# An eight-core two-layer window-similarity kernel: squares taken a whole tile ahead by ScalarE, and the row sums split into three bf16 products

## The chip, the cores and the metric

The kernel runs on the 8 cores of one Trainium2 chip. Each core has its own slab of 132 channels of one image and works without talking to the others. The metric is the device time of the slowest core in microseconds, 999.77 as the median of three runs (999.09 to 1000.07).

## What is computed

x has the shape (2, 256, 256, 384), f32. The same layer is applied twice, with a group norm (32 groups of 12 channels) in front:

```
def layer(x):                       # x: B, H, W, C
    g = group_norm(x, 32 groups, eps=1e-5)
    s     = box_sum(g, axis=W, width 5)
    num   = box_sum(s * s, axis=C, width 20)
    d     = box_sum(box_sum(g * g, axis=W, width 5), axis=C, width 20)
    norm  = number of columns in the window at this w
    return x + nan_to_num(num / (d * norm), nan=1.0)
```

## The kernel before, in words

**Tiles.** The columns w lie in the 128 partitions (two halves of 128). A tile holds 16 rows of the image: 32 segments (row, half) of 132 channels, 2112 KB. There are 16 tiles, 8 slots for them, and 4 blocks of 4 rows (8 segments) in a tile: 64 blocks in each layer, counted q = 0 to 127 over both. The opening loads all 16 tiles for the statistics (`measure`, L613, on VectorE), and the last 8 stay for the first half of layer 0. The others are loaded again when a tile is done and stored. SyncE issues all of the transfers in one order written by hand (L224 to L270): store, wait for the store, wait for the statistics, load the tile eight visits on.

**A block.** In the columns' direction the sum is a product with a band matrix, with the data as the stationary operand. TensorE works through four stages for each block, in this order: `squares_summed(q+1)` (t_ps, L515, f32), `den_summed(q)` (den_ps, L559, 24 bf16 products from three parts), `rows_summed(q+1)` (s_ps, L539, f32), `num_summed(q)` (num_ps, L576, f32). An f32 product is two records in the trace.
- GpSimd: `cut_low(q+1)` (L306), `centre(q+3)` (L287: rows less the mean of their channel group, into `centred`), `add_ratio(q)` (L298: the result into the tile). All three read SBUF twice and write it.
- ScalarE: `take_t(q+1)` (L364: the bf16 top of t_ps), `logs(q)` (L413) and `powers(q)` (L419) for the reciprocal of den_ps, `squares(q+2)` (L354: square of `centred`, in two halves), `take_s(q+1)` (L372: square of s_ps with the mean taken out by the bias).
- VectorE: in layer 0 `whole_den(q)` (L718), in both layers `cut_mid(q+1)` (L733), `approach(q)` (L689), `refine(q)` (L698), `weigh(q)` (L711). Each of the four main ones reads PSUM and one tile in SBUF. In layer 0 there are also `whole_num` (L723) and the statistics of the new tile (L613), 10 groups of 12 channels a visit.

**Who waits for whom.** t_ps, s_ps, den_ps and num_ps have one buffer each. T (squares_summed) of a block waits for the block's squares and for `cut_mid` of the block before, `den_summed` waits for `cut_low` and for `refine` of the block before, `rows_summed` for `take_s` of the block before, `num_summed` for `take_s` and for `weigh` of the block before. ScalarE's `logs` waits for `den_summed` (in layer 0 for `whole_den` after it). GpSimd's `cut_low` waits for `cut_mid`, `add_ratio` for `weigh`. Engines work in their written order.

**Between the layers** the statistics are joined, the means and deviations pass through a short chain over TensorE, ScalarE and VectorE (`finish_sums`, `finish_logs`, `finish`), and dummy products (`warm_up`, L469) keep TensorE working.

Of the kernel before, what the change touches and what calls it, by code (L numbers as in the profile page):

```python
# [23 lines left out]
P = 128  # L24
# [19 lines left out]
SLOTS = 8  # L44
# [11 lines left out]
def top_half(tile):  # L56

    return tile.bitcast(BF16).rearrange("p (n two) -> p n two", two=2)[:, :, 1]


def similarity_layers_kernel(nc, x, bands_w, bands_c, shares, out):
# [16 lines left out]
    assert TILES == 2 * SLOTS and HALVES == 2 and part_start[-1] == BLOCKS  # L78
# [11 lines left out]
    with ExitStack() as ctx:  # L90
# [7 lines left out]
        centred = [sb(f"centred{i}", [P, BSEG, P]) for i in range(2)]  # L98
        square = [sb(f"square{i}", [P, BSEG, P]) for i in range(2)]
# [15 lines left out]
        band_b = sb("band_b", [P, sum(OUT)], BF16)  # L115
        identity = sb("identity", [P, P])
# [43 lines left out]
        rows_squared = sem("rows_squared")  # L160
        t_summed = sem("t_summed")
# [26 lines left out]

        def counted_half(q, halved, b):

            return counted(q, halved) - (1 - b if q in halved else 0)
# [5 lines left out]
        def landed(tile, n):  # L197

            return tile_landed[tile % SLOTS], 16 * (n - (tile % SLOTS >= SLOTS - HALVED and n > 1))

# [23 lines left out]
        with nc.Block() as block:  # L224

            @block.sync
            def _(sp):
# [14 lines left out]
                sp.dma_start(band_c[:], bands_c).then_inc(consts_landed, 16)  # L242
                for layer in range(LAYERS):
                    source = (x, kept)[layer]
                    for v in range(layer * TILES, (layer + 1) * TILES):
                        s = tile_of(v) % SLOTS
                        first_half = v % TILES < SLOTS
                        if layer == 0 and not first_half:
                            break
                        last = v == LAYERS * TILES - 1  # L250
                        if last:
                            for e in range(BLOCKS):
                                for part in pieces(v * BLOCKS + e, LAST):
# [3 lines left out]
                                                 ).then_inc(tile_stored[s], 16)  # L257
                            continue
# [3 lines left out]
                        if first_half:  # L262
                            sp.wait_ge(tile_stored[s], 16 * (layer + 1))
# [4 lines left out]
                for s in range(SLOTS):  # L268
                    final = tile_of(LAYERS * TILES - 1) % SLOTS
                    sp.wait_ge(tile_stored[s], 16 * (3 + BLOCKS * (s == final)))  # L270

            @block.gpsimd
            def _(pool):
                def centre(q):
# [35 lines left out]
                for layer in range(LAYERS):  # L310
# [5 lines left out]
                    for q in range(start, end):  # L316
                        if q + 1 < end:
                            cut_low(q + 1)
                        if q + 3 < end:
                            centre(q + 3)  # L320
                        add_ratio(q)

            @block.scalar
            def _(act):
# [3 lines left out]
                def keep_extra(t):  # L328

                    if t < WHOLE:  # L330
                        act.wait_ge(*landed(t, t // SLOTS + 1))
# [92 lines left out]
                for layer in range(LAYERS):  # L424
# [14 lines left out]
                    for q in range(start, end):  # L439
# [423 lines left out]
```

## Time and profile before

| | us |
|---|---|
| median of three runs | 999.77 |
| the profiled execution | 998.74 |
| its span on the slowest core (core 4) | 996.9 |
| spans of the eight cores | 995.4 to 996.9 |
| TensorE matmul busy | 870.1 (87%) |
| TensorE weight load busy | 855.2 (86%) |
| GpSimd busy | 799.3 (80%) |
| VectorE busy | 781.2 (78%) |
| ScalarE busy | 704.9 (71%) |

The span is the time from the first to the last instruction of a core, and 1.8 us of the profiled execution lie outside it. The shares are averages over the opening (to about 118 us), layer 0 (to about 557), and layer 1 (from about 570 to the end), and say little on one stage. The granted TensorE clock is 0.9 or more of full speed in every slice of the page. Matmul records overlap their successors by the pipeline, so the length of a stage on TensorE is read from the start of its first record to the start of the next stage's.

### The profile page before, as it was taken

The page shows a single profiled execution, that of the slowest core. Times are in us where ns is not written, and L with a number is a line of the kernel's source. Part 1 is how long each engine was busy: PE and PEld are TensorE (multiplying, and loading weights), DVE is VectorE, ACT ScalarE, POOL GpSimd, SP SyncE. Part 2 cuts the span into 40 slices and gives each one's busy share as a digit, 9 for nine tenths or more (in the row PEclk, how much of TensorE's full clock was granted, in tenths as well). Part 3 has the DMA queues.
Part 4 walks back from the last instruction along what each step waited for, and adds up shares of the span by engine and source line. Part 5 has one row for each costly group of instructions (what it writes and reads, how often), then busy time and mean ns, then how long its engine had stood idle before and what let it go on. Part 6 is the DMA issues. An engine that isn't in the chain of part 4 may idle for free.

```text
span 996.9 us, 22512 instructions; the slowest of 8 cores (995.4 to 996.9 us)
## 1 busy us (share of the span) xinstructions
PE 870.1 (87%) x9266; PEld 855.2 (86%) x9266; DVE 781.2 (78%) x1083; ACT 704.9 (71%) x1177; POOL 799.3 (80%) x394
## 2 busy tenths in 40 slices
PE   0000499999999999999999899999999999999997
PEld 0000289999999999999999599999999999999997
DVE  4889768999999999999999867666667666676666
ACT  0000188888888888888887288888888888888885
POOL 0000179999999999999998499999999999999996
PEclk9999999999999999999999999999999999999999
DMA  9999302444444442000000004444434442211114
GB/s 290 344 338 338 107 2 88 145 144 146 153 149 164 162 164 88 2 2 2 2 2 2 1 2 176 173 176 151 162 144 179 156 173 88 88 70 70 71 66 164
DMA packets 9462, 123.27 MB, mean 124 GB/s; under 512 B 1168, under 2 KB 1424, under 8 KB 2192
## 3 DMA queue, kind: packets, MB, share of 16 engines
q1 hardware_dynamic: 9360, 121.82, 34.3%
q8 instruction: 74, 1.21, 0.5%
q14 instruction: 28, 0.23, 0.1%
HBM read 69.92 MB, written 51.90 MB: 122 GB/s over the span
## 4 chain that ended last, share of the span: by engine, by line
PE 79%; DVE 9%; DMA 8%; SPq 2%; ACT 1%; issue 1%; another core or an unknown queue 0%; POOL 0%; POOLq 0%; ACTq 0%; DVEq 0%
PE s_ps L539 21%; PE t_ps L515 21%; PE num_ps L576 21%; PE den_ps L559 14%; DMA tile<-x_dram 5%; DMA band_c<-bands_c_dram 4%; DVE stats L613 2%; DVE den_ps L689 1%; DVE shared L698 1%; DVE shared L711 1%; DVE mid L733 1%; PE t_ps L469 1%; PE num_ps L462 1%; SPq L241 1%; SPq L239 1%
## 5 line engine op out<-in xcount | busy, mean ns | idle before, releaser
L287 POOL TENSOR_TENSOR centred<-tile,mean_row 128x1024 f32<-128x1024 f32 (+3 forms) x130 | 294.6, 2268 | 125.1 <-DVE mean_row L649 125.1
L298 POOL TENSOR_TENSOR tile<-tile,shared 128x960 f32<-128x960 f32 (+1 forms) x129 | 272.1, 2110 | 32.5 <-DVE shared L711 32.5
L306 POOL TENSOR_TENSOR low<-mid 128x1024 bf16<-128x1024 f32 (+3 forms) x131 | 242.7, 1854 | 37.2 <-DVE mid L733 37.1
L539 PE MATMUL s_ps<-band_w,tile 128*128 128x130 f32 (+1 forms) x2048 | 256.1, 278 | 0.0
L515 PE MATMUL t_ps<-band_w,square 128*128 128x130 f32 (+1 forms) x2048 | 250.8, 275 | 1.6 <-DVE mid L733 1.6
L576 PE MATMUL num_ps<-band_c,sT 128*128 128x120 f32 (+1 forms) x2048 | 249.5, 275 | 0.0
L364 ACT ACTIVATE top<-t_ps,rvar_col 128x512 bf16<-128x512 f32 (+1 forms) x256 | 175.6, 687 | 96.3 <-PE t_ps L515 78.5
L576 PEld LDWEIGHTS num_ps<-band_c,sT 128*128 128x128 f32 (+1 forms) x2048 | 240.1, 193 | 0.1
L515 PEld LDWEIGHTS t_ps<-band_w,square 128*128 128x128 f32 (+1 forms) x2048 | 237.6, 187 | 2.7 <-DVE mid L733 1.8
L539 PEld LDWEIGHTS s_ps<-band_w,tile 128*128 128x128 f32 (+1 forms) x2048 | 237.2, 187 | 0.0
L733 DVE SCALAR_TENSOR_TENSOR mid<-t_ps,rvar_col,top 128x1024 f32<-128x1024 f32 (+3 forms) x131 | 164.7, 1258 | 92.5 <-ACT top L364 90.6
L613 DVE BATCH_NORM_STATS2 stats<-tile 128x6 f32<-128x384 f32 (+3 forms) x357 | 166.7, 522 | 24.6 <-DMA tile<-x_dram 24.6
L689 DVE SCALAR_TENSOR_TENSOR den_ps<-den_ps,shared 128x960 f32<-128x960 f32 (+1 forms) x129 | 143.1, 1109 | 52.6 <-ACT shared L419 51.3
L413 ACT ACTIVATE shared<-den_ps 128x480 f32<-128x480 f32 (+1 forms) x254 | 131.6, 549 | 56.4 <-DVE den_ps L718 56.4
L559 PE MATMUL den_ps<-band_b,top 128*128 128x120 bf16 (+1 forms) x1024 | 161.9, 214 | 3.5 <-DVE shared L698 2.9
L559 PE MATMUL den_ps<-band_b,low 128*128 128x120 bf16 (+1 forms) x1024 | 161.9, 214 | 0.0
L559 PE MATMUL den_ps<-band_b,mid 128*128 128x120 bf16 (+1 forms) x1024 | 161.7, 214 | 0.0
L372 ACT ACTIVATE sT<-s_ps,less_col,rstd_col 128x1024 f32<-128x1024 f32 (+1 forms) x128 | 153.4, 1199 | 0.4 <-PE s_ps L539 0.4
L711 DVE SCALAR_TENSOR_TENSOR shared<-num_ps,shared 128x960 f32<-128x960 f32 (+1 forms) x129 | 141.8, 1100 | 9.5 <-DVE num_ps L723 0.8
L698 DVE SCALAR_TENSOR_TENSOR shared<-den_ps,shared 128x960 f32<-128x960 f32 (+1 forms) x129 | 141.8, 1100 | 4.3
L354 ACT ACTIVATE square<-centred 128x512 f32<-128x512 f32 (+1 forms) x256 | 143.1, 610 | 2.2 <-POOL centred L287 2.2
L419 ACT ACTIVATE shared<-shared 128x480 f32<-128x480 f32 (+1 forms) x254 | 133.6, 580 | 0.0
(59 smaller groups left out, 393.0 us busy)
## 6 DMA issues: line engine op xcount, KB each, us to landing
tile<-x_dram SPq DMA_DIRECT2D x23, 2112.0 KB, 29.4
out_dram<-tile SPq DMA_DIRECT2D x15, 2112.0 KB, 7.1
first_layer_out<-tile SPq DMA_DIRECT2D x8, 2112.0 KB, 15.5
tile<-first_layer_out SPq DMA_DIRECT2D x8, 2112.0 KB, 9.7
tile<-x_dram SPq DMA_DIRECT2D x2, 1056.0 KB, 44.9
out_dram<-tile SPq DMA_DIRECT2D x3, 528.0 KB, 3.2
out_dram<-tile SPq DMA_DIRECT2D x2, 264.0 KB, 2.1
band_w<-bands_w_dram SPq DMA_DIRECT2D x1, 512.0 KB, 43.8
```

What stands on the lines that cost most here:

```text
L287: nc.gpsimd.tensor_tensor(centred[q % 2][:, segs, 0:n], rows[:, segs, 0:n], mean_row[:, 0:n].unsqueeze(1).to_broadcast([P, count, n]), ALU ...
L298: nc.gpsimd.tensor_tensor(rows[:, segs, 0:n], rows[:, segs, 0:n], ratio[:, segs, :], ALU.subtract).then_inc(rows_out, 1)
L306: nc.gpsimd.tensor_tensor(low[q % 2][0:n, bank], mid[q % 2][0:n, bank], top_half(mid[q % 2][0:n, :])[:, bank], ALU.subtract).then_inc(low_ ...
L364: nc.scalar.activation(top[q % 2][0:n, bank], t_ps[0:n, bank], ACT.Copy, scale=rvar_col[0:n, :]).then_inc(t_taken, 1)
L372: nc.scalar.activation(sT[q % 2][0:n, :], s_ps[0:n, :], ACT.Square, bias=less_col[0:n, :], scale=rstd_col[0:n, :]).then_inc(s_taken, 1)
L515: last = nc.tensor.matmul(t_ps[0:n, into:into + WN], square[q % 2][:, (2 * b + r) * HALVES + j, 0:n], band_w[:, 1, j, at:at + WN], start=( ...
L539: last = nc.tensor.matmul(s_ps[0:n, into:into + WN], rows[:, (2 * b + r) * HALVES + j, 0:n], band_w[:, 0, j, at:at + WN], start=(r == 0 an ...
L559: last = nc.tensor.matmul(den_ps[:, b * BANK + s * m:b * BANK + (s + 1) * m], part, band_b[0:n, at:at + m], start=(s == 0 and i == 0), sto ...
L576: last = nc.tensor.matmul(num_ps[:, b * BANK + s * m:b * BANK + (s + 1) * m], sT[q % 2][0:n, pixels], band_c[0:n, at:at + m], start=(s == ...
L613: last = nc.vector.bn_stats(stats[:, k, column * 6:(column + 1) * 6], tile[:, :, CG * k:CG * (k + 1)])
L689: nc.vector.scalar_tensor_tensor(sums, sums, TINY, guess, ALU.add, ALU.mult).then_inc(near_done, 1)
L733: nc.vector.scalar_tensor_tensor(mid[q % 2][0:n, bank], t_ps[0:n, bank], rvar_col[0:n, :], top[q % 2][0:n, bank], ALU.mult, ALU.subtract). ...
```

## The change

- The tiles lose a slot (8 to 7). The freed memory holds two whole-tile buffers `square` and the parts `rows_mid` and `rows_low`. `centred` is gone. The loads and stores follow the new count: 9 tiles a layer are fetched again, not 8.
- `centre` (GpSimd) and `squares` (ScalarE, now in place) are done for the first two tiles (visits) of each layer only, 8 blocks of 64. For the others ScalarE's new `tile_squares(q)` works a whole visit ahead: for each channel group k of 12 it squares (mean - x) over the 32 segments of the tile, 384 elements, with the mean as a bias from a column of `mean_row`. A tile has 11 such groups in layer 0 and 10 in layer 1, dealt over the four blocks of the visit before as 2, 3, 3, 3 and 2, 3, 2, 3; they stand where `squares(q+2)` stood, between `powers(q)` and `take_s(q+1)`. The last three are issued in the block after which TensorE starts on the tile, and every T of a tile waits for all of the tile's groups.
- `rows_summed` of the blocks q = 11, 13, ..., 63 (27 blocks) and q = 67 to 127 (61 blocks) uses three bf16 parts of the rows (24 products of 130 columns) in place of 8 f32 products: the top half word, the top half word of `rows_mid`, and `rows_low`. `rows_mid` is cut three blocks ahead, in layer 0 by GpSimd, in layer 1 by VectorE after `weigh(q)`; `rows_low` is cut two blocks ahead by GpSimd. In layer 1 this begins while `centre` still runs.
- VectorE makes a bf16 copy of the band matrix once.

```diff
-SLOTS = 8
+SLOTS = 7
+CENTRED_VISITS = 2
...
+def top_half_rows(rows):
+    return rows.bitcast(BF16).rearrange("p s (c two) -> p s c two", two=2)[:, :, :, 1]
...
-        centred = [sb(f"centred{i}", [P, BSEG, P]) for i in range(2)]
-        square = [sb(f"square{i}", [P, BSEG, P]) for i in range(2)]
+        square = [sb(f"square{i}", [P, SEGS, P]) for i in range(2)]
+        rows_mid = [sb(f"rows_mid{i}", [P, BSEG, P]) for i in range(2)]
+        rows_low = [sb(f"rows_low{i}", [P, BSEG, P], BF16) for i in range(2)]
...
+        band_wb = sb("band_wb", [P, HALVES, W], BF16)
...
+        def square_groups(layer):
+            return -(-IN[layer] // CG)
+        def wait_squared(engine, q, b):
+            visit, e = divmod(q, BLOCKS)
+            layer, v = divmod(visit, TILES)
+            if v < CENTRED_VISITS:
+                engine.wait_ge(rows_squared, 2 * (layer * CENTRED_VISITS * BLOCKS + v * BLOCKS + e) + b + 1)
+            else:
+                engine.wait_ge(tile_squared, sum(square_groups(u // TILES) for u in range(visit + 1)
+                                                 if u % TILES >= CENTRED_VISITS))
+        def squares_of(q, layer):
+            visit, e = divmod(q + 1, BLOCKS)
+            target = visit + 1
+            if visit // TILES != layer or target // TILES != layer or target % TILES < CENTRED_VISITS:
+                return target, range(0)
+            n = square_groups(layer)
+            return target, range(n * e // BLOCKS, n * (e + 1) // BLOCKS)
...
+        def in_thirds(q):
+            if q < NBLOCK:
+                return q % 2 == 1 and q >= CENTRED_VISITS * BLOCKS + 2
+            return q >= NBLOCK + 3
+        def thirds_until(q):
+            return sum(in_thirds(p) for p in range(q + 1))
+        split_blocks = [q for q in range(LAYERS * NBLOCK) if in_thirds(q)]
...
-                    if e == 0 and visit % TILES >= SLOTS:
-                        pool.wait_ge(*landed(tile_of(visit), 3 + layer))
-                    if q >= 2:
-                        pool.wait_ge(rows_squared, 2 * (q - 1))
+                    if layer == 1:
+                        pool.wait_ge(t_summed, 2 * NBLOCK)
                     n = IN[layer]
                     for part in pieces(q, FIRST):
                         segs = slice(part.start * PSEG, part.stop * PSEG)
                         count = segs.stop - segs.start
-                        nc.gpsimd.tensor_tensor(centred[q % 2][:, segs, 0:n], rows[:, segs, 0:n],
+                        into = square[visit % 2][:, e * BSEG + segs.start:e * BSEG + segs.stop, 0:n]
+                        nc.gpsimd.tensor_tensor(into, rows[:, segs, 0:n],
                                                 mean_row[:, 0:n].unsqueeze(1).to_broadcast([P, count, n]),
                                                 ALU.subtract).then_inc(rows_centred, 1)
+                def cut_rows_mid(q):
+                    visit, e = divmod(q, BLOCKS)
+                    k = thirds_until(q) - 1
+                    rows = place(q)[1][:, :, 0:P]
+                    if visit % TILES >= SLOTS:
+                        pool.wait_ge(*fetched(visit))
+                    if k >= 2:
+                        pool.wait_ge(s_summed, split_blocks[k - 2] + 1)
+                    nc.gpsimd.tensor_tensor(rows_mid[k % 2][:], rows, top_half_rows(rows), ALU.subtract
+                                            ).then_inc(rows_mid_cut, 1)
+                def cut_rows_low(q):
+                    k = thirds_until(q) - 1
+                    pool.wait_ge(rows_mid_cut, k + 1)
+                    n = IN[q // NBLOCK]
+                    mid_rows = rows_mid[k % 2][:, :, 0:n]
+                    nc.gpsimd.tensor_tensor(rows_low[k % 2][:, :, 0:n], mid_rows, top_half_rows(mid_rows), ALU.subtract
+                                            ).then_inc(rows_low_cut, 1)
...
-                        if q + 3 < end:
+                        if q + 3 < start + CENTRED_VISITS * BLOCKS:
                             centre(q + 3)
+                        if layer == 0 and q + 3 < end and in_thirds(q + 3):
+                            cut_rows_mid(q + 3)
+                        if q + 2 < end and in_thirds(q + 2):
+                            cut_rows_low(q + 2)
                         add_ratio(q)
...
-                    if q >= 2:
-                        act.wait_ge(t_summed, 2 * (q - 1))
+                    visit, e = divmod(q, BLOCKS)
                     for b in range(2):
-                        act.wait_ge(rows_centred, counted_half(q, FIRST, b))
-                        half = slice(b * PSEG, (b + 1) * PSEG)
-                        nc.scalar.activation(square[q % 2][:, half, 0:n], centred[q % 2][:, half, 0:n], ACT.Square
-                                             ).then_inc(rows_squared, 1)
+                        act.wait_ge(rows_centred, centred_half(q, b))
+                        part = square[visit % 2][:, e * BSEG + b * PSEG:e * BSEG + (b + 1) * PSEG, 0:n]
+                        nc.scalar.activation(part, part, ACT.Square).then_inc(rows_squared, 1)
+                def tile_squares(q):
+                    layer = q // NBLOCK
+                    visit, groups = squares_of(q, layer)
+                    if len(groups):
+                        if visit % TILES >= SLOTS:
+                            act.wait_ge(*fetched(visit))
+                        act.wait_ge(t_summed, 2 * BLOCKS * (visit - 1))
+                        rows = tiles[tile_of(visit) % SLOTS]
+                        for k in groups:
+                            c = slice(CG * k, min(CG * (k + 1), IN[layer]))
+                            nc.scalar.activation(square[visit % 2][:, :, c], rows[:, :, c], ACT.Square, scale=-1.0,
+                                                 bias=mean_row[:, CG * k:CG * k + 1]).then_inc(tile_squared, 1)
...
-                        if q + 2 < end:
+                        if q + 2 < start + CENTRED_VISITS * BLOCKS:
                             squares(q + 2)
+                        tile_squares(q)
...
-                        pe.wait_ge(rows_squared, 2 * q + b + 1)
+                        wait_squared(pe, q, b)
...
-                                                        square[q % 2][:, (2 * b + r) * HALVES + j, 0:n],
+                                                        square[visit % 2][:, e * BSEG + (2 * b + r) * HALVES + j, 0:n],
...
+                    if in_thirds(q):
+                        pe.wait_ge(constants_set, 2)
+                        pe.wait_ge(rows_low_cut, thirds_until(q))
...
-                                last = nc.tensor.matmul(s_ps[0:n, into:into + WN],
-                                                        rows[:, (2 * b + r) * HALVES + j, 0:n],
-                                                        band_w[:, 0, j, at:at + WN], start=(r == 0 and j == 0),
-                                                        stop=(r == 1 and j == HALVES - 1), skip_group_check=True)
+                                seg = (2 * b + r) * HALVES + j
+                                if in_thirds(q):
+                                    k, band = (thirds_until(q) - 1) % 2, band_wb[:, j, at:at + WN]
+                                    parts = (top_half_rows(rows[:, :, 0:P])[:, seg],
+                                             top_half_rows(rows_mid[k][:])[:, seg], rows_low[k][:, seg, :])
+                                else:
+                                    parts, band = (rows[:, seg, 0:n],), band_w[:, 0, j, at:at + WN]
+                                height = P if in_thirds(q) else n
+                                for i, part in enumerate(parts):
+                                    last = nc.tensor.matmul(s_ps[0:height, into:into + WN], part, band,
+                                                            start=(r == 0 and j == 0 and i == 0),
+                                                            stop=(r == 1 and j == HALVES - 1 and i == len(parts) - 1),
+                                                            skip_group_check=True)
                     last.then_inc(s_summed, 1)
...
+                def cut_rows_mid(q):
+                    visit, e = divmod(q, BLOCKS)
+                    k = thirds_until(q) - 1
+                    rows = place(q)[1][:, :, 0:IN[1]]
+                    if visit % TILES >= SLOTS:
+                        dve.wait_ge(*fetched(visit))
+                    if k >= 2:
+                        dve.wait_ge(s_summed, split_blocks[k - 2] + 1)
+                    nc.vector.tensor_tensor(rows_mid[k % 2][:, :, 0:IN[1]], rows, top_half_rows(rows), ALU.subtract
+                                            ).then_inc(rows_mid_cut, 1)
...
+                        nc.vector.tensor_copy(band_wb[:], band_w[:, 0, :, :]).then_inc(constants_set, 1)
...
+                        if layer == 1 and q + 3 < end and in_thirds(q + 3):
+                            cut_rows_mid(q + 3)
```

Left out are the moved buffers' semaphores, the bookkeeping of SyncE (its store and load order is the same, with `again = TILES - SLOTS` = 9 tiles replaced), and the waits renamed from `landed` to `arrived` and `fetched`.

## Rows read from the trace of the kernel before

**Rows 1.** The page, part 1: busy time, share of the span and instructions of each engine
```profile
PE 870.1 (87%) x9266; PEld 855.2 (86%) x9266; DVE 781.2 (78%) x1083; ACT 704.9 (71%) x1177; POOL 799.3 (80%) x394
```

**Rows 2.** Timeline of TensorE in layer 0: start us, us, engine, line, instruction, count
```profile
306.07 2.01 PE L539 MATMUL s_ps<-band_w,tile 128*128 128x130 f32 x16
307.92 1.94 PE L576 MATMUL num_ps<-band_c,sT 128*128 128x120 f32 x16
309.69 1.96 PE L515 MATMUL t_ps<-band_w,square 128*128 128x130 f32 x16
311.49 0.22 PE L559 MATMUL den_ps<-band_b,top 128*128 128x120 bf16 x1
...
312.69 0.22 PE L559 MATMUL den_ps<-band_b,low 128*128 128x120 bf16 x1
```

**Rows 3.** Timeline of TensorE in layer 1
```profile
702.39 2.00 PE L539 MATMUL s_ps<-band_w,tile 128*120 128x130 f32 x16
...
705.99 1.95 PE L515 MATMUL t_ps<-band_w,square 128*120 128x130 f32 x16
708.92 1.99 PE L539 MATMUL s_ps<-band_w,tile 128*120 128x130 f32 x16
```

**Rows 4.** Timeline of VectorE in layer 0; in brackets idle time before and its releaser
```profile
306.27 0.18 DVE L718 TENSOR_TENSOR den_ps<-den_ps,extra_addden 128x16 f32<-128x16 f32 x1 [0.31 <-PE den_ps L559]
```

**Rows 5.** Timeline of ScalarE in layer 0
```profile
306.49 1.03 ACT L413 ACTIVATE shared<-den_ps 128x480 f32<-128x480 f32 x2 [0.79 <-DVE den_ps L718]
...
308.39 1.15 ACT L354 ACTIVATE square<-centred 128x512 f32<-128x512 f32 x2
...
310.86 1.52 ACT L364 ACTIVATE top<-t_ps,rvar_col 128x512 bf16<-128x512 f32 x2 [0.22 <-PE t_ps L515]
```

**Rows 6.** Groups of instructions by line and form, whole span: busy us, mean ns of one
```profile
L354 ACT ACTIVATE square<-centred 128x512 f32<-128x512 f32 x128 | 73.5, 628 | 1.2 <-POOL centred L287 1.2
L336 ACT ACTIVATE shared<-tile 128x64 f32<-128x64 f32 x16 | 4.2, 260 | 103.7 <-DMA tile<-x_dram 103.7
L430 ACT ACTIVATE shared<-shared,extra_scale 128x1024 f32<-128x1024 f32 x1 | 1.2, 1240 | 1.7 <-DVE extra_scale L635 1.7
L681 DVE TENSOR_TENSOR extra_addnum<-shared,extra_addnum 128x512 f32<-128x512 f32 x1 | 0.7, 683 | 0.0
```

**Rows 7.** Timeline of GpSimd in layer 1
```profile
703.61 1.89 POOL L306 TENSOR_TENSOR low<-mid 120x1024 bf16<-120x1024 f32 x1 [0.47 <-DVE mid L733]
705.46 2.23 POOL L287 TENSOR_TENSOR centred<-tile,mean_row 128x960 f32<-128x960 f32 x1
707.66 2.02 POOL L298 TENSOR_TENSOR tile<-tile,shared 128x864 f32<-128x864 f32 x1
```

**Rows 8.** Timeline of VectorE in layer 1
```profile
706.32 1.06 DVE L711 SCALAR_TENSOR_TENSOR shared<-num_ps,shared 128x864 f32<-128x864 f32 x1
708.78 1.28 DVE L733 SCALAR_TENSOR_TENSOR mid<-t_ps,rvar_col,top 120x1024 f32<-120x1024 f32 x1 [1.41 <-ACT top L364]
```

**Rows 9.** Timeline of ScalarE in layer 1
```profile
703.92 1.08 ACT L354 ACTIVATE square<-centred 128x480 f32<-128x480 f32 x2
...
707.15 1.51 ACT L364 ACTIVATE top<-t_ps,rvar_col 120x512 bf16<-120x512 f32 x2 [1.05 <-PE t_ps L515]
```

**Rows 10.** Timeline of VectorE in two places, alone and beside GpSimd
```profile
100.44 0.16 DVE L627 COPY stats<-lane_mv 128x11 f32<-128x11 f32 x1
...
121.51 2.40 DVE L635 TENSOR_SCALAR extra_scale<-share_col,mean_row,rstd_row 128x3 f32<-128x3 f32 x1
...
546.99 1.43 DVE L627 COPY stats<-lane_mv 128x11 f32<-128x11 f32 x1
```

**Rows 11.** Timeline of GpSimd at the same two places
```profile
119.06 4.82 POOL L287 TENSOR_TENSOR centred<-tile,mean_row 128x512 f32<-128x512 f32 x3 [118.62 <-DVE mean_row L649]
...
546.17 2.22 POOL L298 TENSOR_TENSOR tile<-tile,shared 128x960 f32<-128x960 f32 x1 [2.57 <-DVE shared L711]
```

**Rows 12.** Timeline of VectorE in the opening, one tile of 16
```profile
69.22 5.15 DVE L613 BATCH_NORM_STATS2 stats<-tile 128x6 f32<-128x384 f32 x11 [1.25 <-DMA tile<-x_dram]
```

More of the change, by code:

```diff
@@ L77, in similarity_layers_kernel @@
     part_start = [sum(LAST_PARTS[:i]) for i in range(len(LAST_PARTS) + 1)]
-    assert TILES == 2 * SLOTS and HALVES == 2 and part_start[-1] == BLOCKS
+    assert TILES < 3 * SLOTS and HALVES == 2 and part_start[-1] == BLOCKS
     assert COLUMNS == TILES - 1 + len(LAST_PARTS)
@@ L160, in similarity_layers_kernel @@
         rows_squared = sem("rows_squared")
+        tile_squared = sem("tile_squared")
+        rows_mid_cut = sem("rows_mid_cut")
+        rows_low_cut = sem("rows_low_cut")
         t_summed = sem("t_summed")
@@ L187, in counted, with centred_half @@
             return q + 1 + sum(p <= q for p in halved)
+        def centred_half(q, b):
+            layer = q // NBLOCK
+            before = layer * (CENTRED_VISITS * BLOCKS + 1)
+            return before + q - layer * NBLOCK + 2 - (1 - b if q in FIRST else 0)
         def counted_half(q, halved, b):
@@ L195, in pieces, with arrived, fetched @@
             return [slice(0, 1), slice(1, 2)] if q in halved else [slice(0, 2)]
-        def landed(tile, n):
-            return tile_landed[tile % SLOTS], 16 * (n - (tile % SLOTS >= SLOTS - HALVED and n > 1))
+        arrivals = [t % SLOTS for t in range(WHOLE)] + [
+            tile_of(layer * TILES + v) % SLOTS for layer in range(LAYERS) for v in range(SLOTS, TILES)]
+        def arrived(i):
+            return tile_landed[arrivals[i]], 16 * arrivals[:i + 1].count(arrivals[i])
+        def fetched(visit):
+            layer, v = divmod(visit, TILES)
+            return arrived(WHOLE + layer * (TILES - SLOTS) + v - SLOTS)
+        def square_groups(layer):
+            return -(-IN[layer] // CG)
+        def wait_squared(engine, q, b):
+            visit, e = divmod(q, BLOCKS)
+            layer, v = divmod(visit, TILES)
+            if v < CENTRED_VISITS:
[17 more added lines that the diff above has]
+        split_blocks = [q for q in range(LAYERS * NBLOCK) if in_thirds(q)]
         def both_banks(ps, layer):
@@ L242, in _ @@
                 sp.dma_start(band_c[:], bands_c).then_inc(consts_landed, 16)
+                stored = [0] * SLOTS
                 for layer in range(LAYERS):
                     source = (x, kept)[layer]
+                    again = TILES - SLOTS
                     for v in range(layer * TILES, (layer + 1) * TILES):
                         s = tile_of(v) % SLOTS
-                        first_half = v % TILES < SLOTS
-                        if layer == 0 and not first_half:
+                        replaced = v % TILES < again
+                        if layer == 0 and not replaced:
                             break
@@ L257, in _ @@
                                                  ).then_inc(tile_stored[s], 16)
+                                    stored[s] += 1
                             continue
@@ L261, in _ @@
                         sp.dma_start(rows_of(target, tile_of(v)), tiles[s][:]).then_inc(tile_stored[s], 16)
-                        if first_half:
-                            sp.wait_ge(tile_stored[s], 16 * (layer + 1))
+                        stored[s] += 1
+                        if replaced:
+                            sp.wait_ge(tile_stored[s], 16 * stored[s])
                             if layer == 0:
@@ L268, in _ @@
                 for s in range(SLOTS):
-                    final = tile_of(LAYERS * TILES - 1) % SLOTS
-                    sp.wait_ge(tile_stored[s], 16 * (3 + BLOCKS * (s == final)))
+                    sp.wait_ge(tile_stored[s], 16 * stored[s])
             @block.gpsimd
@@ L330, in keep_extra @@
                     if t < WHOLE:
-                        act.wait_ge(*landed(t, t // SLOTS + 1))
+                        act.wait_ge(*arrived(t))
                     else:
@@ L530, in rows_summed @@
                     if e == 0 and visit % TILES >= SLOTS:
-                        pe.wait_ge(*landed(tile_of(visit), 3 + q // NBLOCK))
+                        pe.wait_ge(*fetched(visit))
+                    if in_thirds(q):
+                        pe.wait_ge(constants_set, 2)
+                        pe.wait_ge(rows_low_cut, thirds_until(q))
                     if q >= 1:
@@ L735, in cut_mid @@
                                                        ).then_inc(mid_cut, 1)
+                def cut_rows_mid(q):
+                    visit, e = divmod(q, BLOCKS)
+                    k = thirds_until(q) - 1
[6 more added lines that the diff above has]
+                                            ).then_inc(rows_mid_cut, 1)
                 def share(visit, e, late):
@@ L760, in _ @@
                     if t < WHOLE:
-                        dve.wait_ge(*landed(t, t // SLOTS + 1))
+                        dve.wait_ge(*arrived(t))
                     else:
```

1 line of the change is left out of this document (added).

## The prediction

> **What bounds the kernel now.** I read the page first: no engine is above 87% [rows 1], which as an average over opening, two layers and a join bounds nothing. So I went to the timelines of one block in each layer. In layer 0 TensorE's four stages stand end to start: S (rows_summed) 306.07 to 307.92 is 1.85 us, N (num_summed) 1.77, T (squares_summed) 1.80, and D (den_summed) 24 products at (312.69 - 311.49) / 23 = 52 ns, 1.25. Together 6.67 us a block with no gap [rows 2]. In layer 1 a block is 708.92 - 702.39 = 6.53 [rows 3]. TensorE is the bound in both. The others have little room. VectorE in layer 0 idles 0.31 us a block [rows 4], ScalarE 0.79 + 0.22 = 1.01 in layer 0 [rows 5] and 1.05 in layer 1 [rows 9]. GpSimd in layer 1 works 1.85 + 2.20 (start to start) + 2.02 = 6.07 of 6.53 [rows 7]. VectorE in layer 1 has its gap between the end of weigh (706.32 + 1.06 = 707.38) and the next cut_mid at 708.78: 1.40 us [rows 8].
>
> **Part 1, TensorE, S in three bf16 parts.** D costs 52 ns a product with 120 columns. In layer 1, with 108 columns, (708.92 - 705.99 - 1.80) / 24 = 47 ns [rows 2, 3]. So 12 columns are 5 ns, and 130 columns 57 ns: S becomes 24 x 57 = 1.37 us from 1.84, less 0.47. I take 0.46. If the change of data type costs at each end, at worst 0.40; the three-part D has the same strided middle part and the same loads, so I know of no more. Alone: 27 blocks x 0.46 = -12.4 in layer 0, 61 x 0.46 = -28.1 in layer 1. Whether it reaches the end depends on the rest.
>
> **Part 2, ScalarE, squares by group.** A group is 384 elements with a bias pointer. From 260 ns (64 elements) and 628 (512) an element costs 0.82 ns, so 384 cost 523. The 1024-element row with scale and bias pointers took 1240 where this line gives 1047, so a pointer is 0.10, and the group 0.62 [rows 6]. The 64-element row reads runs of 2 elements, so runs of 12 should cost nothing extra. Pairs overlap by 0.11 (2 x 0.628 against 1.15) [rows 5], so start to start is 0.51. Three groups last 2 x 0.51 + 0.62 = 1.64. In the last block before a new tile they start where squares start now, 308.39, and end at 310.03; with 0.1 for the semaphore T can start at 310.13. It started at 309.69, and would with the shorter S at 309.23. All of T waits for all groups, so TensorE stands 0.90 us once a tile, for 13 tiles (visits 3 to 15), and 0.44 for visit 2, where S is still f32: **+12.1**. Behind that wait stand D, S and N of the block, so nothing covers it. It gives back what part 1 brings in layer 0. In layer 1 the groups end at 703.92 + 1.64 = 705.56, T may start at 705.66 and would at 705.99 - 0.46 = 705.53 [rows 3, 9]: 0.13 once a tile, if TensorE is the bound there at all.
> ScalarE's throughput: 11 x 0.51 against 8 x 0.52 a tile is +0.36 a block of its 1.01 idle, fine. In blocks 3 to 5 of a layer it does both kinds of squares: +1.0, +1.5, +1.5 against 1.01 idle. That is 1.0 over, in layer 0 between 0 (buffers cover it) and 1.0. I take **+1.0**. Layer 0 together: -12.4 + 12.1 + 1.0 = **+0.7** (-2 to +4).
>
> **Part 3, GpSimd in layer 0.** centre goes (2.35 at 1024 elements), and in every second block rows_mid comes, in the others rows_low. A pair of blocks needs twice cut_low 1.85 and add_ratio 2.25 (2.02 scaled from 864 to 960), rows_low 1.85 (cut_low's form) and rows_mid 1.85 to 2.35: at most 12.4 of 12.9 [rows 7]. It fits: 0. VectorE needs 6.67 - 0.31 = 6.36 a block [rows 4], which lags 0.15 in a short block and catches up in the long one: 0 to +0.1 a pair, in the range.
>
> **Part 4, VectorE and GpSimd in layer 1.** VectorE gets rows_mid: 960 elements, two inputs in SBUF. Such an instruction with 512 took 683 ns with GpSimd idle [rows 6]; 864 elements with one input in PSUM took 1.06 [rows 8]; so 960 take about 1.16, of which 1.0 reads. The gap is 1.40 - 0.46 = 0.94 in the shorter block, and the 0.2 that misses is covered, as the next cut_mid may be 2 us late before T waits. By time alone it is free. But is it free beside GpSimd? A copy of 11 elements takes 0.16 us alone and 1.43 beside add_ratio, and ends at 548.42, where add_ratio ends at 548.39; a 3-element scale takes 2.40 and ends at 123.91, where the three centre end at 123.88 [rows 10, 11]. So there are VectorE instructions that GpSimd's shut out whole, until the running one ends, and they get in between two of GpSimd's. The four main ones, with PSUM and one SBUF input, are not held: 706.32 ran its 1.06 beside centre [rows 7, 8]. No row has two whole SBUF inputs beside GpSimd. The copies and scales that were held read only SBUF, as rows_mid does, so I put it with them, the nearest rows, and let it hold GpSimd out in turn. Then a block costs the sum: cut_low 1.85 + rows_low 1.75 (960 elements) + add_ratio 2.02 + rows_mid's reading 1.0 = 6.62. The copy got in some 0.1 before GpSimd's recorded end and a semaphore costs about as much again, so between 6.45 and 6.85, and I take 6.58: +0.05 on 57 blocks = **+2.6** (-5 to +18). GpSimd is then the bound and part 1's 28 us are gone. In four blocks (65 to 68) centre still runs: 6.58 + 2.20 = 8.78, 4 x 2.25 = 9.0, less about 1 that the buffers hold: **+8** (6 to 10).
> The rule that speaks against this edit is in the Trainium skill, "SBUF — State Buffer", section Who interferes with whom: a VectorE instruction with two SBUF inputs contends with a GpSimd one that reads SBUF, and the later blocks until the first finishes. By it the sum is mine; without it the layer 1 terms are those of the first rival.
>
> **Part 5, the rest.** One slot less: in the opening VectorE measures a tile in 5.2 us and waits 1.25 for the next to land, so a slot is free 5.2 us after its tile landed, with six more transfers queued, and they never stop [rows 12]; the constants are queued behind the last tile as before. SyncE's one more store and load a layer have over five visits of 26 us. All 0. If the cover went, it would be up to 6 us in the opening. The bf16 copy of the band (some 0.5) falls where VectorE waits for ScalarE's top: 0 to +0.5.
>
> **Sum.** 998.74 (the profiled execution, 1.0 below the median) + 0.7 + 2.6 + 8 = **1010.0**. Its own range, from the bounds: 999 to 1028.
>
> **Rivals.**
> (A) rows_mid does not contend with GpSimd. For it: the four main instructions also read SBUF and run free, and only copies and scales are seen held. Then layer 1 runs at 6.53 - 0.46 + 0.13 / 4 = 6.10: 57 x -0.43 = -24.5. The four early blocks cost GpSimd 1.85 + 2.20 + 1.75 + 2.02 = 7.82, 4 x 1.29 = +5.2, less 1 for the buffers. 998.74 + 0.7 - 24.5 + 4.2 = **979**. Chance 0.26. It ends on the faster side, and the sign turns where layer 1's block falls under 6.53 - 8.7 / 57 = 6.38.
> (B) They contend, but only for the inner part of each, so that starts and ends hide and a block is 6.30: 57 x -0.23 = -13, early blocks +7: **993**. Against it: the held copy shows only 0.1 hidden. Chance 0.12, of it 0.03 within 0.2%.
> (C) Strided runs do cost ScalarE: at 0.8 us a group three of them end 0.87 later, 14 times in layer 0: +12 on top, **1022**. The point from which ScalarE binds layer 1 is (6.58 - 4.49) / 2.5 = 0.84, with 4.49 its other work (5.48 - 0.99). Against it the 260 ns row. Chance 0.10, slower.
> (D) All that my sum holds: 0.52, of it 0.50 slower and 0.02 within 0.2%.
>
> **How the numbers follow.** 0.2% (2 us) is about what a measurement can tell from no change. Faster: A 0.26 + B 0.09 less nothing from the others, and I give 0.01 of A to no change: 0.34. Same: 0.03 + 0.02 + 0.01 = 0.06. Slower: 0.50 + 0.10 = 0.60. The time is that of D, the likeliest. The range must reach A, so 977 to 1023; left out are the lower half of A's spread and the top of C and D.
>
> **What would show it.** In layer 1: rows_mid at more than 1.3 us on average, ending with a GpSimd instruction or holding add_ratio's start, GpSimd with no idle time, TensorE waiting for rows_low or cut_low or cut_mid, blocks of about 6.6 us. Blocks of 6.1 and rows_mid at 1.16 say A. In layer 0: one wait of T for the squares of a whole tile every four blocks, 0.9 us, S at 1.37 in every second block, groups of squares at 0.62. Wrong in the whole would be a layer 0 shorter by 10 us, an opening that ends later than 118, or an S that does not shrink.

## The result, and the profile after

The changed kernel takes 1010.09 us (median, 1009.10 to 1011.01) against 999.92, a ratio of 1.0103 [1.0086, 1.0121]: slower by 10 us. The forecast was 1010.0. The profiled execution took 1009.10, its slowest core is core 5 with a span of 1007.2. Runs in which the cores of a die ran slower at a lower granted clock are left out of the medians below. Page after, part 1, which answers to [rows 1]:

```profile
PE 849.2 (84%) x9970; PEld 824.3 (82%) x9970; DVE 896.3 (89%) x1145; ACT 734.0 (73%) x1247; POOL 807.5 (80%) x397
```

TensorE's busy time fell by 21 us and VectorE's rose by 115, while 61 new VectorE instructions of 1.16 us would be 71. The groups after say where the rest is (mean ns of one behind the busy time; rows_mid's 131.4 are more than the 115, as in these records an instruction begins a little before the one ahead of it ends):

```profile
L378 POOL TENSOR_TENSOR tile<-tile,shared 128x864 f32<-128x864 f32 x63 | 180.9, 2872 | 0.8 <-DVE shared L820 0.8
L449 ACT ACTIVATE square<-tile,mean_row 128x384 f32<-128x384 f32 x280 | 153.0, 608 | 0.0
L378 POOL TENSOR_TENSOR tile<-tile,shared 128x960 f32<-128x960 f32 x64 | 142.7, 2230 | 52.8 <-DVE shared L820 52.8
L854 DVE TENSOR_TENSOR rows_mid<-tile 128x960 f32<-128x960 f32 x61 | 131.4, 2155 | 0.0
L648 PE MATMUL s_ps<-band_wb,tile 128*128 128x130 bf16 x704 | 124.6, 220 | 19.4 <-POOL rows_low L368 14.8 <-issue 4.1
```

rows_mid takes 2.16 us, not 1.16, and add_ratio of layer 1 (864 elements) 2.87, where [rows 7] has 2.02; add_ratio of layer 0, with no rows_mid on VectorE beside it, is unchanged at 2.23. The last row has TensorE standing before S for GpSimd's rows_low. The timelines of one block in layer 1, GpSimd and then VectorE, answer to [rows 7] and [rows 8]:

```profile
743.04 1.89 POOL L386 TENSOR_TENSOR low<-mid 120x1024 bf16<-120x1024 f32 x1
744.89 1.79 POOL L368 TENSOR_TENSOR rows_low<-rows_mid 128x960 bf16<-128x960 f32 x1
746.64 2.95 POOL L378 TENSOR_TENSOR tile<-tile,shared 128x864 f32<-128x864 f32 x1
749.53 1.90 POOL L386 TENSOR_TENSOR low<-mid 120x1024 bf16<-120x1024 f32 x1
```

```profile
744.56 1.06 DVE L820 SCALAR_TENSOR_TENSOR shared<-num_ps,shared 128x864 f32<-128x864 f32 x1
745.54 2.16 DVE L854 TENSOR_TENSOR rows_mid<-tile 128x960 f32<-128x960 f32 x1
747.62 1.27 DVE L842 SCALAR_TENSOR_TENSOR mid<-t_ps,rvar_col,top 120x1024 f32<-120x1024 f32 x1
```

Read the two together. rows_mid is issued at 745.54, while rows_low runs; it ends at 747.70, 1.0 us after rows_low (746.68). add_ratio is recorded from 746.64 and lasts 0.93 us more than alone. So each waits for the other once, and GpSimd has no gap: 1.85 + 1.75 + 2.89 = 6.49 us from one cut_low to the next, where before TensorE set 6.53. The Trainium skill, "SBUF — State Buffer", section Who interferes with whom, has it that a VectorE instruction with two SBUF inputs contends with a GpSimd one that reads SBUF, by an exclusive lock. The trace agrees: rows_mid waits for what is left of rows_low, and then takes 0.93 us from add_ratio.

In layer 0 the timeline of TensorE has the lost time in front of T (products of den_summed and of the bf16 s are left out):

```profile
306.12 0.22 PE L668 MATMUL den_ps<-band_b,top 128*128 128x120 bf16 x1
...
307.38 0.22 PE L648 MATMUL s_ps<-band_wb,tile 128*128 128x130 bf16 x1
...
308.74 2.00 PE L685 MATMUL num_ps<-band_c,sT 128*128 128x120 f32 x16
311.36 2.02 PE L612 MATMUL t_ps<-band_w,square 128*128 128x130 f32 x16 [0.62 <-ACT square L449]
```

S is 308.74 - 307.38 = 1.36 us. N starts at 308.74, and in a block without the wait it takes 1.83 (322.52 to 324.35), so T could have started at 310.57 and stood 0.79 us. The waits are 14, one for each tile of layer 0 that is squared by groups. On ScalarE the reason (answers to [rows 5]):

```profile
307.80 1.03 ACT L508 ACTIVATE shared<-den_ps 128x480 f32<-128x480 f32 x2 [0.79 <-DVE den_ps L827]
308.72 1.10 ACT L514 ACTIVATE shared<-shared 128x480 f32<-128x480 f32 x2
309.70 1.51 ACT L449 ACTIVATE square<-tile,mean_row 128x384 f32<-128x384 f32 x3
```

The three groups end at 311.21, and T follows at 311.36. A group of 384 elements takes 608 ns. Layer 0 works on 128 channels, ten groups of 12 and one of 8, so the last of a tile has 256 elements and takes 504 ns:

```profile
L449 ACT ACTIVATE square<-tile,mean_row 128x256 f32<-128x256 f32 x14 | 7.0, 504 | 0.0
```

The Trainium skill, "ScalarE: Activation LUTs", section What ACT_TABLE_LOAD costs, has a bias pointer at some 93 ns and a formula that gives, as an estimate, 600 ns for 384 elements. The trace agrees with its 608.

Splitting the span at the product that turns the deviations (the last step before a layer's blocks) places the 10 us:

| slowest core | opening | layer 0 | layer 1 |
|---|---|---|---|
| before | 121.0 | 450.3 | 425.6 |
| after | 121.9 | 452.6 | 432.7 |

On the other cores layer 0 took up to 451.3 before (after, 452.6 to 452.8), and layer 1 425.6 before, 432.0 to 432.2 after on six cores. Cores 3 and 5 alone have 432.7; the last section comes back to them.

### The profile page after: what moved, and what is told of

Its sections match the earlier page's. It is cut to its first block, busy times and chain, and to the rows that moved or that the text cites. A ratio compares the mean times of both kernels' runs of the same rounds, so it can differ in the third digit from the quotient of the medians.

```text
span 1007.2 us, 24129 instructions; the slowest of 8 cores (1004.3 to 1007.2 us)
## 1 busy us (share of the span) xinstructions
PE 849.2 (84%) x9970; PEld 824.3 (82%) x9970; DVE 896.3 (89%) x1145; ACT 734.0 (73%) x1247; POOL 807.5 (80%) x397
## 4 chain that ended last, share of the span: by engine, by line
POOL 39%; PE 33%; DMA 9%; DVE 9%; ACT 7%; issue 2%; SPq 1%; POOLq 0%; ACTq 0%; DVEq 0%
POOL tile L378 17%; POOL low L386 11%; PE t_ps L612 11%; POOL rows_low L368 10%; PE num_ps L685 7%; PE den_ps L668 7%; PE s_ps L648 7%; DMA tile<-x_dram 6%; DMA band_c<-bands_c_dram 3%; DVE stats L722 2%; ACT square L449 2%; ACT shared L508 2%; ACT shared L514 1%; DVE den_ps L798 1%; DVE shared L807 1%
## 5 line engine op out<-in xcount | busy, mean ns | idle before, releaser
L378 POOL TENSOR_TENSOR tile<-tile,shared 128x960 f32<-128x960 f32 (+1 forms) x129 | 325.8, 2526 | 55.6 <-DVE shared L820 55.6
L612 PE MATMUL t_ps<-band_w,square 128*128 128x130 f32 (+1 forms) x2048 | 253.2, 276 | 10.7 <-ACT square L449 9.0
L685 PE MATMUL num_ps<-band_c,sT 128*128 128x120 f32 (+1 forms) x2048 | 254.2, 278 | 0.0
L368 POOL TENSOR_TENSOR rows_low<-rows_mid 128x960 bf16<-128x960 f32 (+1 forms) x88 | 162.7, 1849 | 0.0
L449 ACT ACTIVATE square<-tile,mean_row 128x384 f32<-128x384 f32 (+1 forms) x294 | 158.5, 603 | 0.0
L648 PE MATMUL s_ps<-band_wb,tile 128*128 128x130 bf16 x704 | 124.6, 220 | 19.4 <-POOL rows_low L368 14.8
L348 POOL TENSOR_TENSOR square<-tile,mean_row 128x1024 f32<-128x1024 f32 (+3 forms) x18 | 36.9, 2062 | 126.0 <-DVE mean_row L758 126.0
```

Source lines behind the costliest of these rows:

```text
L368: nc.gpsimd.tensor_tensor(rows_low[k % 2][:, :, 0:n], mid_rows, top_half_rows(mid_rows), ALU.subtract).then_inc(rows_low_cut, 1)
L378: nc.gpsimd.tensor_tensor(rows[:, segs, 0:n], rows[:, segs, 0:n], ratio[:, segs, :], ALU.subtract).then_inc(rows_out, 1)
L449: nc.scalar.activation(square[visit % 2][:, :, c], rows[:, :, c], ACT.Square, scale=-1.0, bias=mean_row[:, CG * k:CG * k + 1]).then_inc(ti ...
L612: last = nc.tensor.matmul(t_ps[0:n, into:into + WN], square[visit % 2][:, e * BSEG + (2 * b + r) * HALVES + j, 0:n], band_w[:, 1, j, at:at ...
L648: last = nc.tensor.matmul(s_ps[0:height, into:into + WN], part, band, start=(r == 0 and j == 0 and i == 0), stop=(r == 1 and j == HALVES - ...
L685: last = nc.tensor.matmul(num_ps[:, b * BANK + s * m:b * BANK + (s + 1) * m], sT[q % 2][0:n, pixels], band_c[0:n, at:at + m], start=(s == ...
```

## The experiments

The theory: VectorE's subtraction with two SBUF inputs and GpSimd's instructions shut each other out, which makes layer 1 cost GpSimd's sum plus 1 us; in layer 0 the squares of a tile end too late. The rival: VectorE is simply full in layer 1, and in layer 0 another engine would bind anyway. Each kernel is compared with the kernel before on its own chip.

**E1, one input.** VectorE's work stays, the second SBUF input goes:

```diff
-nc.vector.tensor_tensor(rows_mid[k % 2][:, :, 0:IN[1]], rows, top_half_rows(rows), ALU.subtract).then_inc(rows_mid_cut, 1)
+nc.vector.bn_stats(spare[:, 0:6], rows[:, 0:BSEG // 2, :])
+nc.vector.bn_stats(spare[:, 6:12], rows[:, BSEG // 2:BSEG, :]).then_inc(rows_mid_cut, 1)
```

> The changed kernel, but in layer 1 VectorE runs two statistics instructions of 480 elements over the same rows (one SBUF input each, some 1.2 us together) in place of the subtraction with two SBUF inputs (rows_mid keeps old contents, so the part for s is left out). Theory of shutting out (VectorE's two-input instruction and GpSimd's exclude each other): add_ratio goes back from 2.95 to 2.03 us, layer 1 runs at TensorE's 1.80 + 1.13 + 1.36 + 1.83 = 6.12 a block, 57 x -0.38 - 4 x 0.9 = -25, near 985 us. Rival (VectorE's queue is simply full, or GpSimd is slow for another reason): VectorE's work is unchanged, so the time stays within 3 us of 1010.

Measured: 985.42 us, 0.9870 [0.9854, 0.9887] of before. Timeline of VectorE in layer 1, then of GpSimd:

```profile
745.54 1.06 DVE L821 SCALAR_TENSOR_TENSOR shared<-num_ps,shared 128x864 f32<-128x864 f32 x1
746.51 0.65 DVE L855 BATCH_NORM_STATS2 spare<-tile 128x6 f32<-128x480 f32 x1
747.08 0.64 DVE L856 BATCH_NORM_STATS2 spare<-tile 128x6 f32<-128x480 f32 x1
747.64 1.27 DVE L843 SCALAR_TENSOR_TENSOR mid<-t_ps,rvar_col,top 120x1024 f32<-120x1024 f32 x1
```

```profile
746.67 2.03 POOL L379 TENSOR_TENSOR tile<-tile,shared 128x864 f32<-128x864 f32 x1 [0.17 <-DVE shared L821]
748.98 1.89 POOL L387 TENSOR_TENSOR low<-mid 120x1024 bf16<-120x1024 f32 x1 [0.28 <-DVE mid L843]
```

VectorE works just as long (1.13 us for both) right beside add_ratio, which is back at 2.03, and GpSimd idles 0.45 us a block. Layer 1 takes 410.5 us instead of 432.7, at TensorE's 6.12 a block (6.17 and 6.22 in two of four). The rival falls: VectorE's time was not it. The edit takes away the second SBUF input and also the write of 960 elements, but the write isn't what excludes GpSimd: cut_mid (L843) writes 1024 elements into SBUF with one input there, and runs its 1.27 beside the same add_ratio. What is left is the second SBUF input. Whether its form (every second half word) matters too is not tested.

**E2, half of the cut.** `half = slice(0, BSEG // 2)` on the three operands.

> The changed kernel, but the subtraction for rows_mid in layer 1 covers 480 of 960 elements (half of the part is left out). Theory: it holds GpSimd for 0.5 us, not 1.0; the sum 5.6 + 0.5 = 6.1 is then at TensorE's 6.12, so the block is 6.12 to 6.2 and the time 986 to 991, with add_ratio near 2.5 us. Rival (VectorE full): about the same fall, but add_ratio and the others keep 2.03 us.

Measured: 988.27 (one run, before 997.92). Groups of GpSimd, whole span:

```profile
L378 POOL TENSOR_TENSOR tile<-tile,shared 128x864 f32<-128x864 f32 x63 | 148.1, 2350 | 11.9 <-DVE shared L820 6.2
```

add_ratio is at 2.35, 0.32 over its own 2.03 for half the elements, against 0.84 for all. The expectation had it near 2.5. On core 7 the halved rows_mid starts at 743.76 and add_ratio at 743.92, so 0.16 of the 0.5 us fall into the gap that GpSimd now has. The 988 alone would also suit the rival; the 2.35 does not.

**E3, the cut twice.** One more `tensor_tensor` of the same operands into a spare tile in front.

> The changed kernel with the subtraction issued twice in layer 1 (the first into a spare tile). Theory: GpSimd is held for 0.93 us more a block: 6.50 + 0.93 = 7.43, 57 x 0.93 + 4 = +57, near 1067 us, more if a GpSimd instruction gets in between the two. Rival (no exclusion, VectorE's own time): 4.4 + 2 x 1.1 = 6.6 a block, near 1016.

Measured: 1145.75 (one run, before 997.92), 79 us over the theory's 1067. VectorE and GpSimd in layer 1:

```profile
803.38 1.59 DVE L855 TENSOR_TENSOR spare<-tile 128x960 f32<-128x960 f32 x1
804.89 2.97 DVE L856 TENSOR_TENSOR rows_mid<-tile 128x960 f32<-128x960 f32 x1
812.20 1.58 DVE L855 TENSOR_TENSOR spare<-tile 128x960 f32<-128x960 f32 x1
```

```profile
802.16 1.79 POOL L369 TENSOR_TENSOR rows_low<-rows_mid 128x960 bf16<-128x960 f32 x1
803.91 2.94 POOL L379 TENSOR_TENSOR tile<-tile,shared 128x864 f32<-128x864 f32 x1
809.14 1.89 POOL L387 TENSOR_TENSOR low<-mid 120x1024 bf16<-120x1024 f32 x1 [2.29 <-DVE mid L843]
```

The number is a miss, and the case that the expectation had as an aside decides: add_ratio gets in between the two cuts, and the second one waits it out (2.97 us, to 807.86, where add_ratio ended at 806.85). Now VectorE carries the waits and is the bound, at 812.20 - 803.38 = 8.82 us a block, and GpSimd idles 2.29 (the granted clock is 1.00 from 800 to 818 us). In these rows the two engines take turns, and neither goes first throughout.

**E4, s in parts in layer 0 only.** `in_thirds` returns False for q >= 64.

> The changed kernel with s in bf16 parts in layer 0 only. Theory: layer 1 goes back to 6.53 a block, bound by TensorE, as ScalarE's groups just end in time; layer 1 takes the 425.6 us of before instead of 432.7, so 1003 us; what is left over 999.9 is layer 0's +2.3 and the opening's +0.9. Rival (the squares by tile cost in layer 1 too): over 1006.

Measured: 1001.58, 1.0041 [1.0026, 1.0056]. Layer 0 takes 452.5 and layer 1 427.3 with TensorE at 6.53 a block. The 427.3 is core 2's alone; the other seven have 425.6 or 425.7, as before, and in the first 10 us of the layer (572 to 582) the granted clock was 0.83 on core 2 and 1.00 on the seven. So the tile squares cost layer 1 nothing while its S is f32, and the whole layer 0 part of the change, with 27 cheaper blocks in it, is a small loss.

**E5, the groups dealt otherwise.**

```diff
-return target, range(n * e // BLOCKS, n * (e + 1) // BLOCKS)
+cuts = [0, 4, 7, 10, 11] if n == 11 else [0, 3, 6, 8, 10]
+return target, range(cuts[e], cuts[e + 1])
```

> The changed kernel with a tile's groups of squares dealt 4, 3, 3, 1 over the four blocks (2 and 3 of 10 in layer 1: 3, 3, 2, 2), so that one group, not three, stands before a new tile in layer 0. Theory: the trace after shows T start 5.24 us after den_summed where TensorE alone needs 4.45, so 0.79 a tile is lost for 13 tiles, and less for one; with one group left the squares end a microsecond earlier and the loss is gone: layer 0 shorter by 10.5, the whole 10 us below the changed kernel, about level with the kernel before. Rival (the loss is hidden by VectorE, which is nearly full in layer 0): less than 4 us gained.

Measured: 997.40, 0.9988 [0.9978, 0.9998], which is 0.0115 of before, or 11.5 us, under the changed kernel. Layer 0 takes 442.2 us in place of 452.6, and no T waits for the groups in it. The waits that the forecast charged with 12.1 us were real (10.4), and only a matter of the order.

**E6 and E7, fewer blocks in parts in layer 1.** `q % 2 == 1` in both layers from their tenth block on (E6), `q % 4 != 0` in layer 1 (E7).

> The changed kernel with s in bf16 parts in every second block of both layers from the tenth on. Theory: GpSimd and VectorE exclude each other only in every second block, a pair of blocks costs GpSimd 2 x 3.87 + 1.75 + 0.93 = 10.4, less than TensorE's 6.53 + 6.12 = 12.65, so 27 blocks of layer 1 gain 0.41: 11 us below the kernel with s in parts in layer 0 only (ratio to before 1.004), 0.993 of before. Rival (any use of the two-input subtraction costs its hold once a block): no gain over that kernel.

> As e6, but in layer 1 three of four blocks (41 blocks). Theory by sums: GpSimd 3.87 + 0.75 x 2.68 = 5.9 a block on average, under TensorE's 6.22, so 41 x 0.41 = 17 us below the kernel with parts in layer 0 only: 0.987 of before. If three blocks in a row at 6.5 cannot be caught up in the fourth, 0.990 or more.

Measured: E6 993.57, 0.9948 [0.9930, 0.9966]; E7 987.67, 0.9893 [0.9875, 0.9911]. Layer 1 takes 418.6 and 412.9 us against E4's 427.3: 8.7 and 14.4 saved, where 11 and 17 were expected. The 2 to 3 us that are missing are waits for the squares. E7, ScalarE's last groups before a new tile and the T of three blocks:

```profile
748.05 1.61 ACT L449 ACTIVATE square<-tile,mean_row 128x384 f32<-128x384 f32 x3
```

```profile
743.59 1.95 PE L612 MATMUL t_ps<-band_w,square 128*120 128x130 f32 x16
749.81 2.00 PE L612 MATMUL t_ps<-band_w,square 128*120 128x130 f32 x16
756.39 1.95 PE L612 MATMUL t_ps<-band_w,square 128*120 128x130 f32 x16
```

The groups end at 749.66 and T follows 0.15 later, as in layer 0. The two blocks take 6.22 and 6.58 us where 6.12 and 6.53 would do, some 2 us over the 13 or 14 tiles. With that, the steps are as expected: 41 blocks in parts save 14.4 us, where all 61 cost 5.4 over E4.

**E8, E7 with E5's dealing.**

> e7 with the dealing of e5. Theory: the two losses lie in different layers and add, so 10 us below e7: 0.977 of before, some 976 us.

Measured: 974.78, 0.9759 [0.9744, 0.9775], faster than both kernels, and 13 us below E7 for the expected 10. Layer 0 is 442.2 as in E5, layer 1 409.2, 3.7 less than in E7. So the two losses did not lie in different layers alone: with two groups, not three, before a new tile E7's waits are gone (blocks of 6.12 and 6.53), and the other 1.6 us are the clock at the start of layer 1, which was 1.00 on all eight cores here and 0.83 on cores 4 and 5, the slowest, in E7. The windows of the two layers (busy us of PE, PEld, DVE, ACT and POOL, granted clock, DMA) show TensorE busy in all of both:

```profile
200.00:500.00 300.00, 300.00 (x3524) 299.23 (x3521) 280.04 (x398) 263.83 (x453) 274.97 (x140) 1.00 0.32 112
620.00:950.00 330.00, 330.00 (x4131) 329.26 (x4130) 285.83 (x253) 295.21 (x498) 308.50 (x146) 1.00 0.36 142
```

**E9, parts of layer 1 from its tenth block.** `return q >= NBLOCK + CENTRED_VISITS * BLOCKS + 2`.

> The changed kernel with the bf16 parts of layer 1 beginning at its block 10, not at its block 3, so that rows_low and the held GpSimd never meet centre. Theory: four blocks of 8.69 us become blocks of TensorE's 6.53, the rest of layer 1 stays at 6.50, so 8 to 9 us below the changed kernel, ratio to before near 1.002. Rival (GpSimd's queue of the first blocks is hidden by the start of the layer, where everything waits anyway): less than 3 us.

Measured: 998.57, 1.0004 [0.9994, 1.0014]: 10 us under the changed kernel. Layer 1 takes 424.1 in place of 432.7, less than the 425.6 of before. So the whole loss of layer 1 lay in its first blocks, and the other 54 blocks in parts bring 3 us over E4 where E7's 41 bring 14.

**E10, six slots.** `SLOTS = 6`.

> The changed kernel with 6 tile slots in place of 7. Theory (slots cost nothing, the opening is bound by the transfers): the constants land between 109 and 112.5 us as in all the runs so far and the time is the changed kernel's within 3 us. Rival (each slot less delays the opening): they land 1 us or more later than 112.5 on most cores, and the time is above 1013.

Measured: 1007.40 (one run, before 998.13). The constants land at 110.0 to 111.8 us on the eight cores, as before at 110.0 to 111.4. A slot costs nothing that these runs can tell. The 110.5 to 112.3 of the changed kernel's profiled execution are not its doing either: the seven-slot kernels E1 to E4, on another chip, have 109.2 to 111.0.

## Why the prediction was right, point by point

The path was right (GpSimd's sum with rows_mid in it in layer 1, the squares before each new tile in layer 0), and both are shown by experiments. Several terms missed, and one step of the reasoning was too wide.

- **Part 1** gave 0.46 a block. S is 1.36 us as forecast, but N right behind it rose from 1.77 to 1.83. Before, S was the f32 stage behind the bf16 one, and that 0.05 moved with the boundary. S and N together went from 3.62 to 3.19, a gain of 0.43, and in layer 1 TensorE alone needs 6.12 (E1), not 6.07: the term was 7% too large. For 88 blocks that is 2.6 us, hidden in layer 1 behind GpSimd.
- **Part 2** had the wait of T at 0.90 a tile; it is 0.79, as the three groups last 1.51 us and not 1.64: the eleventh group was taken for 12 channels and has 8. Over 13 tiles and the smaller one the forecast was 12.1, E5 recovers 10.4 in layer 0. In layer 1 the 0.13 a tile is borne out where TensorE is the bound (E7, 0.15). Layer 0 came to +1.3 to +2.3 (451.3 to 452.6 on core 5, 450.3 to 452.6 on the slowest cores) for +0.7, inside its bounds. Of this +1.1 lies between its first T and its last (121.12 to 543.43 before, 121.97 to 545.42 after). The other 0.2 to 1.2 us lie behind the last T, in the join of the layers, for which the forecast had nothing; their cause stays open.
- **Part 3** held. rows_mid on GpSimd takes 1.89, the lower of the two bounds, and the shorter blocks of layer 0 last 6.25.
- **Part 4, steady blocks:** 6.58 forecast, 6.50 measured. 57 blocks are 1.7 us shorter than before rather than 2.6 longer. The reading holds GpSimd 0.93 us, not 1.0. The forecast put rows_mid with the copies and scales since those "read only SBUF". That class is too wide: the statistics of E1 read only SBUF too, and they neither wait (0.65 us each) nor hold add_ratio (2.03). Against GpSimd rows_mid was rightly placed, but not by this reason alone.
- **Part 4, first blocks:** 8.78 forecast, and GpSimd's cut_lows in the first blocks are 8.69 apart:

```profile
599.96 1.89 POOL L386 TENSOR_TENSOR low<-mid 120x1024 bf16<-120x1024 f32 x1
601.81 2.23 POOL L348 TENSOR_TENSOR square<-tile,mean_row 128x960 f32<-128x960 f32 x1
604.00 2.70 POOL L368 TENSOR_TENSOR rows_low<-rows_mid 128x960 bf16<-128x960 f32 x1
606.66 2.03 POOL L378 TENSOR_TENSOR tile<-tile,shared 128x864 f32<-128x864 f32 x1
608.65 1.89 POOL L386 TENSOR_TENSOR low<-mid 120x1024 bf16<-120x1024 f32 x1
```

  (After, timeline of GpSimd.) The instruction held here is rows_low, 2.70 for 1.79. 4 x 2.16 = 8.6 us, and E9 takes 8.6 out of layer 1 on the slowest cores (9.6 on most). Forecast +8.
- **Part 5** held for the slot (E10). The opening itself was 0.9 us longer, for a forecast of 0.
- **The range of the sum.** The bounds of the terms add up to 998 and 1031, not to 999 and 1028.
- **The rivals.** A's mechanism is refuted by E1, and its number was 7 us too low: with the contention gone the kernel is 12.5 us under the one before, where A had 19.7, as layer 0 and TensorE's 6.12 came out worse than it assumed. B is refuted by the 6.50. C is refuted by the 0.608 of a group with runs of 12.

So layer 1 is +7.1 (forecast +10.6), layer 0 +2.3 (+0.7), and the opening +0.9 (0), which by E1 to E4 and E10 is the chance of the transfers: 10.3 us of span, for 11.3. (Of the +7.1 some 0.6 is the clock of cores 3 and 5; the other cores have +6.5.) That the total agrees to 0.1 us is partly luck: the forecast started from an execution 1 us under the median, and the terms of steady blocks and of layer 0 missed in opposite directions.

## What to carry to other kernels

Before moving an elementwise instruction to an idle VectorE, count its SBUF tensor inputs. With two, beside GpSimd instructions that read SBUF as here, its time adds to GpSimd's in one sum, and each waits out the other's running instruction; the two sums (GpSimd's plus these, and TensorE's) say how many blocks may use it. One input alone is no pass: the copy of 11 elements in [rows 10] reads one tile in SBUF and was held to 1.43 us, while E1's statistics were not. So look for the same kind of instruction in the trace beside a busy GpSimd. When work is done ahead for a whole tile, look at what is issued in the last block before the tile is needed, and deal the least of it there. And keep new work out of the blocks where the old work, here centre, still runs.

## What was not expected of the hardware

In the changed kernel's first blocks of layer 1 TensorE waits up to 2.41 us at a time for rows_low, and the granted clock falls for a moment. Windows of core 5 (busy us by engine, then the clock):

```profile
610.00:615.00 5.00, 3.23 (x43) 3.06 (x42) 4.66 (x4) 3.56 (x7) 5.00 (x3) 1.00 0.00 0
615.00:618.00 3.00, 2.36 (x27) 2.39 (x27) 1.96 (x2) 2.48 (x6) 3.00 (x3) 0.74 0.00 0
618.00:621.00 3.00, 3.00 (x20) 3.00 (x20) 0.35 (x1) 0.92 (x1) 3.00 (x2) 0.69 1.07 451
621.00:625.00 4.00, 4.00 (x63) 3.99 (x62) 4.00 (x3) 3.25 (x7) 4.00 (x3) 1.00 0.49 205
```

One N took 2.98 us to the start of T (617.47 to 620.45) where those of the steady blocks take 1.82, so a part of the stretch ran at the lower level of 1.2 GHz. Before the fall TensorE was busy 3.23 of 5 us. It cost nothing there, as GpSimd's cut_lows stay 8.7 us apart across it (617.33 to 626.01). All eight cores show such falls in these blocks: the other six at other times, with 0.76 in 603 to 610 us and 0.72 in 620 to 626, where cores 3 and 5 have 1.00. In E9, without the gaps, it stays at 1.00 on all eight from 585 to 640 us.

One more fall does cost time. In 574 to 584 us, at the start of layer 1, the clock is 0.83 on cores 3 and 5 and 1.00 on the other six. There TensorE is the bound, and the second T after the turned deviations starts 12.3 us behind them on those two cores and 10.7 on the six. Before and in E8 all eight cores have 1.00 at this place; in E1, E4, E7 and E9 one or two have 0.83, and as the slowest core sets the time, that is 1.7 us. What makes it fall on some cores is not shown.
